# Field tiles of four fields that serve two items, and longer rings, in a recommender tower

**Trace summary.** One profiled execution on the slowest core, in us unless ns is written; L12 is line 12 of the kernel. 1 busy time (PEld: TensorE's weight loads), 2 busy tenths in 40 slices (PEclk: granted clock), 3 DMA queues, 4 the chain that ended last, 5 costly groups with the idle time before them and its releaser, 6 DMA issues.

```text
span 289.1 us, 2730 instructions; the slowest of 8 cores (279.2 to 289.1 us)
## 1 busy us (share of the span) xinstructions
PE 260.9 (90%) x866; PEld 162.5 (56%) x866; DVE 223.2 (77%) x210; ACT 160.2 (55%) x198; POOL 215.5 (75%) x133
## 2 busy tenths in 40 slices
PE   0999916999759999999999999999999999999997
PEld 0445603457445676567656755675567556755764
DVE  0357617599296999899989998999899989949520
ACT  4246421487226883688278827872787377627213
POOL 4776983099972998899889988998899349924800
PEclk9999985999979999999999999999999999996899
DMA  6849299996699859967995899489957999100000
GB/s 153 240 83 203 60 212 244 227 222 152 143 231 220 193 167 244 231 143 210 230 223 124 229 228 231 102 226 220 214 122 210 220 220 242 29 0 0 1 0 2
DMA packets 17697, 48.09 MB, mean 166 GB/s; under 512 B 3377, under 2 KB 9090, under 8 KB 14098
## 3 DMA queue, kind: packets, MB, share of 16 engines
q1 hardware_dynamic: 12850, 44.66, 66.9%
q10 hardware_dynamic: 2784, 2.72, 3.5%
q0 software_dynamic: 2048, 0.53, 2.0%
HBM read 47.14 MB, written 0.75 MB: 166 GB/s over the span
## 4 chain that ended last, share of the span: by engine, by line
POOL 42%; PE 27%; issue 23%; DVE 4%; ACT 2%; DMA 2%; ACTq 0%; POOLq 0%; DVEq 0%
POOL z_lo_P L364 28%; POOL emb L353 14%; PE psum L438 5%; PE psum L455 4%; PE psum L444 4%; PE psum L504 4%; PE psum L445 3%; DMA xrep<-w0b 2%; DVE z_cut L733 2%; PE psum L420 1%; PE psum L490 1%; PE psum L470 1%; PE psum L471 1%; ACT y L531 1%; DVE psum L733 1%
## 5 line engine op out<-in xcount | busy, mean ns | idle before, releaser
L364 POOL TENSOR_TENSOR z_lo_P<-z_cut,z_hi 128x1024 fp32r<-128x1024 f32 x64 | 151.8, 2400 | 37.5 <-ACT z_hi L602 37.3
L444 PE MATMUL psum<-z_hi,w_hi 128*128 128x512 f32 x192 | 82.4, 429 | 15.0 <-ACT z_hi L602 10.0
L602 ACT ACTIVATE z_hi<-z_cut 128x1024 fp32r<-128x1024 f32 x64 | 67.8, 1059 | 32.1 <-DVE z_cut L733 22.1
L445 PE MATMUL psum<-z_hi,w_lo 128*128 128x512 f32 x192 | 77.0, 401 | 0.0
L353 POOL DMA_INDIRECT emb<-table,index_sb x64 | 63.2, 988 | 17.7 <-issue 17.1
L733 DVE TENSOR_TENSOR z_cut<-xrep,psum 128x1024 f32<-128x1024 f32 x62 | 74.0, 1214 | 0.9 <-DMA xrep<-x_rows 0.9
L438 PE MATMUL psum<-z_whole,w_full 128*128 128x512 f32 x128 | 63.2, 618 | 0.4 <-issue 0.4
L444 PEld LDWEIGHTS psum<-z_hi,w_hi 128*128 128x128 f32 x192 | 36.9, 192 | 34.6 <-ACT z_hi L602 18.8
L733 DVE TENSOR_TENSOR z_whole<-xrep,psum 128x1024 f32<-128x1024 f32 x32 | 38.9, 1215 | 16.6 <-ACT psum L531 13.5
L455 PE MATMUL psum<-z_lo_P,w_hi 128*128 128x512 f32 x128 | 48.3, 459 | 2.6 <-POOL z_lo_P L364 2.5
L733 DVE TENSOR_TENSOR psum<-xrep,psum 128x1024 f32<-128x1024 f32 x32 | 39.2, 1224 | 4.4 <-DMA xrep<-x_rows 4.0
(11 more groups left out here) (62 smaller groups left out, 124.6 us busy)
## 6 DMA issues: line engine op xcount, KB each, us to landing
xrep<-x_rows SPq DMA_DIRECT2D x64, 512.0 KB, 18.2
z<-x_rows SPq DMA_DIRECT2D x14, 512.0 KB
x<-x_rows SPq DMA_DIRECT2D x7, 256.0 KB, 3.6
xrep<-w_cut ACTq DMA_DIRECT2D x2, 768.0 KB
emb<-table,index_sb POOLq DMA_INDIRECT x64
w_full<-w_whole ACTq DMA_DIRECT2D x1, 512.0 KB
x_rows<-emb SPq DMA_DIRECT2D x8, 64.0 KB, 1.5
wt_sb<-wt SPq DMA_DIRECT2D x2, 256.0 KB, 20.0
```

The costliest lines, as they stand in the source:

```text
L364: pool.tensor_tensor(z_lo["P"][:, slot(b, it, "P", LOW_RING["P"]), :, :], z_cut[:, slot(b, it, "P", CUT_RING), :, :], z_hi[:, slot(b, it, ...
L444: pe.matmul(acc, w_hi[:, w, m, :], z_hi[:, z, m, :], start=(first and m == 0), stop=False)
L445: mm = pe.matmul(acc, w_lo[:, w, m, :], z_hi[:, z, m, :], start=False, stop=(last and m == 1))
L602: act.activation(z_hi[:, slot(b, it, "DP", HIGH_RING), :, :], z, ACT.Copy).then_inc(hi_ready, 1)
```

**Starting point.**

- time of the profiled execution: 291.0 us
- its span, slowest core: 289.1 us
- spans of the 8 cores: 279.2 to 289.1 us
- mean granted TensorE clock of the slowest core: 0.965
- TensorE matmul, busy: 260.9 us (90%)
- VectorE, busy: 223.2 us (77%)
- GpSimd, busy: 215.5 us (75%)
- ScalarE, busy: 160.2 us (55%)
- DMA: 48.09 MB, mean 166 GB/s
- chain that ended last: GpSimd 42%, TensorE 27%, issue 23%

**Computes.**

```python
e = jnp.stack([tbl_0[ids[:, 0]], ...], axis=1)       # rows x 32 fields x 16
x0 = h = e
for i in range(3):                                   # _cin_forward
    z = (x0[:, :, None, :] * h[:, None, :, :]).reshape(B, F * G, E)
    y = relu(jnp.einsum('oc,bce->boe', Ws[i], z) + bs[i][None, :, None])   # 128 outputs
    if i != 2: x_keep, h = y[:, :64, :], y[:, 64:, :]
    else:      x_keep = y
    xs.append(x_keep)
z = jnp.sum(jnp.concatenate(xs, axis=1), axis=2)     # rows x 256
h = jnp.concatenate([z, dense_ctx], axis=1)
h = jnp.maximum(h @ W_top1 + b_top1, 0.0)            # 272 -> 512
h = jnp.maximum(h @ W_top2 + b_top2, 0.0)            # 512 -> 256
y = h @ W_top3
```

**Modification.** A field tile now holds four fields, each copied to 32 partitions, and there are 8 of them a block in place of 16. Items 0 to 3 of a layer multiply them by h as before (`h_same`), items 4 to 7 by h with its two halves of 32 rows exchanged (`h_turned`, four more ScalarE instructions a layer). The weights are ordered to match on the host. A block's tiles are 2 MB instead of 4 MB, loaded as 8 DMAs of 256 KB. The rings are longer. h of layers 1 and 2 share one bank. Block 0's items all use loaded tiles; the placing of its first two items by TensorE and the selectors for it are gone, and two matmuls are added to the row of them that runs ahead of the main loop. The first layer of the top network and the relus of the kept halves are at other places in the order.

```diff
-WHOLE_RING = 3
-CUT_RING = 4
-HIGH_RING = 4
-LOW_RING = {"D": 1, "P": 4}
+WHOLE_RING = 4
+CUT_RING = 6
+HIGH_RING = 6
+LOW_RING = {"D": 2, "P": 6}
...
-ACT_Y0 = 15
+ACT_Y0 = 5
+ACT_TURN = (-1, -1, 0, 1)
+ACT_Y1 = 10
...
-WARM_GAP = 2
-PE_TOP1 = 7
+WARM_GAP = 4
+PE_TOP1 = {7: (0, 1), 13: (2,)}
...
-        xrep = sb("xrep", [P, 2, KT, TOK])
+        xrep = sb("xrep", [P, 2, TILES, TOK])
...
-        h0, h1 = psum[:, 3, :], psum[:, 4, :]
+        h_same, h_turned = psum[:, 3, :], psum[:, 4, :]
...
             def load_rep(n, g):
-                runs = {} if n else {"max_dma_last_dim": 2048}
+                tiles = TILES // LOADS
                 if n >= 2:
-                    sp.wait_ge(z_ready, items_until(n - 2, ITEMS.index((2, 2 * g + 1))))
-                for half in range(2):
-                    first = half * KT + 4 * g
-                    fields = x_rows[n, first:first + 4, :].rearrange("(o k) t -> o (k t)", o=1)
-                    sp.dma_start(xrep[half * HALF:(half + 1) * HALF, n % 2, 4 * g:4 * g + 4, :]
+                    sp.wait_ge(z_ready, items_until(n - 2, ITEMS.index((2, MATES + (g + 1) * tiles // 2 - 1))))
+                for q in range(QUADS):
+                    first = q * TILES + g * tiles
+                    fields = x_rows[n, first:first + tiles, :].rearrange("(o k) t -> o (k t)", o=1)
+                    sp.dma_start(xrep[q * QUAD:(q + 1) * QUAD, n % 2, g * tiles:(g + 1) * tiles, :]
...
-            load_rep(0, 1)
-            load_rep(0, 2)
+            for g in range(LOADS):
+                load_rep(0, g)
             store_x(1)
             load_x4(1)
-            load_rep(0, 3)
             load_z0(1)
-            load_rep(0, 0)
...
+            def turn_h0(n, q):
+                if n and q == 0:
+                    act.wait_ge(z_ready, items_until(n - 1, L2_END))
+                rows = slice(HALF, HALF + QUAD) if q % 2 else slice(HALF + QUAD, P)
+                relu(h_turned[q * QUAD:(q + 1) * QUAD, :], acc0[rows, :], bias_sb[rows, 1:2]).then_inc(h0_turned, 1)
...
             def end_layer1(n):
                 layer_done(act, n, 1)
-                if n:
-                    act.wait_ge(z_ready, items_until(n - 1, L2_END))
-                relu(h1[0:HALF, :], acc1[0:HALF, :], bias_sb[0:HALF, 3:4])
-                relu(h1[HALF:P, :], acc1[0:HALF, :], bias_sb[0:HALF, 3:4]).then_inc(h1_ready, 1)
+                act.wait_ge(z_ready, items_until(n, L1_END))
+                relu(h_same[0:HALF, :], acc1[0:HALF, :], bias_sb[0:HALF, 3:4])
+                relu(h_same[HALF:P, :], acc1[0:HALF, :], bias_sb[0:HALF, 3:4]).then_inc(h1_ready, 1)
+                for q in range(QUADS):
+                    rows = slice(0, QUAD) if q % 2 else slice(QUAD, HALF)
+                    relu(h_turned[q * QUAD:(q + 1) * QUAD, :], acc1[rows, :], bias_sb[rows, 3:4]).then_inc(h1_turned, 1)
...
-                h = h0 if layer == 1 else h1
-                if placed:
-                    dve.tensor_tensor(z, h0_rows.unsqueeze(1).broadcast_to([P, 2, TOK]), rep_placed[p],
-                                      ALU.mult).then_inc(z_ready, 1)
-                    return
-                dve.tensor_tensor(z, xrep[:, b % 2, 2 * p:2 * p + 2, :],
+                h = h_same if p < MATES else h_turned
+                dve.tensor_tensor(z, xrep[:, b % 2, 2 * (p % MATES):2 * (p % MATES) + 2, :],
                                   h.unsqueeze(1).broadcast_to([P, 2, TOK]), ALU.mult).then_inc(z_ready, 1)
```

More of the change, by code:

```diff
@@ L45 @@
 PAIRS = KT // 2
+QUAD = 32
+QUADS = P // QUAD
+TILES = FIELDS // QUADS
+MATES = TILES // 2
+LOADS = 2
 SHIFTS = FIELDS // 2
@@ L180, in build @@
         spread_hi, spread_lo = z_hi[:, 1, 0, :], z_hi[:, 1, 1, :]
-        select_rep = z_hi[:, 3, 0, :].rearrange("p (k m) -> p k m", m=P)
-        rep_placed = [psum[:, 1:3, :], psum[:, 6:8, :]]
-        h0_rows = y2[:, :]
         emb_hi, emb_lo = z_hi[:, 2, 0, 0:WIDE], z_hi[:, 2, 0, WIDE:2 * WIDE]
-        top1_acc = [psum[:, bank, 0:CORE_ROWS] for bank in (0, 3, 5, 1)]
+        top1_acc = [psum[:, bank, 0:CORE_ROWS] for bank in (0, 5, 1, 3)]
         top2_acc = [psum[:, bank, 0:CORE_ROWS] for bank in (4, 6)]
@@ L200, in build @@
         select_ready, emb_cut, emb_low = sem("select_ready"), sem("emb_cut"), sem("emb_low")
-        group_placed, h0_rows_ready = sem("group_placed"), sem("h0_rows_ready")
         spread_ready, x4_placed, tile_placed = sem("spread_ready"), sem("x4_placed"), sem("tile_placed")
@@ L205, in build @@
         x4_ready, zsq_ready, z0_ready = sem("x4_ready"), sem("zsq_ready"), sem("z0_ready")
-        rep_loaded = [[sem(f"rep_loaded_{turn}_{g}") for g in range(KT // 4)] for turn in range(2)]
+        rep_loaded = [[sem(f"rep_loaded_{turn}_{g}") for g in range(LOADS)] for turn in range(2)]
         z_ready, hi_ready, hi_used = sem("z_ready"), sem("hi_ready"), sem("hi_used")
@@ L210, in build @@
         l0_done = sem("l0_done")
-        h0_ready, h1_ready = sem("h0_ready"), sem("h1_ready")
+        h0_ready, h0_turned = sem("h0_ready"), sem("h0_turned")
+        h1_ready, h1_turned = sem("h1_ready"), sem("h1_turned")
         y0_ready, y1_ready, y2_ready = sem("y0_ready"), sem("y1_ready"), sem("y2_ready")
@@ L312, in load_rep @@
             def load_rep(n, g):
-                runs = {} if n else {"max_dma_last_dim": 2048}
+                tiles = TILES // LOADS
                 if n >= 2:
-                    sp.wait_ge(z_ready, items_until(n - 2, ITEMS.index((2, 2 * g + 1))))
-                for half in range(2):
-                    first = half * KT + 4 * g
-                    fields = x_rows[n, first:first + 4, :].rearrange("(o k) t -> o (k t)", o=1)
-                    sp.dma_start(xrep[half * HALF:(half + 1) * HALF, n % 2, 4 * g:4 * g + 4, :]
+                    sp.wait_ge(z_ready, items_until(n - 2, ITEMS.index((2, MATES + (g + 1) * tiles // 2 - 1))))
[3 more added lines that the diff above has]
+                    sp.dma_start(xrep[q * QUAD:(q + 1) * QUAD, n % 2, g * tiles:(g + 1) * tiles, :]
                                  .rearrange("p k t -> p (k t)"),
-                                 fields.broadcast_to([HALF, 4 * TOK]), **runs).then_inc(rep_loaded[n % 2][g], 16)
+                                 fields.broadcast_to([QUAD, tiles * TOK])).then_inc(rep_loaded[n % 2][g], 16)
             sp.dma_start(ids_sb[:, :, :], index).then_inc(ids_loaded, 16)
@@ L326, in _ @@
             sp.wait_ge(x_stored[0], 16)
-            load_rep(0, 1)
-            load_rep(0, 2)
+            for g in range(LOADS):
+                load_rep(0, g)
             store_x(1)
             load_x4(1)
-            load_rep(0, 3)
             load_z0(1)
-            load_rep(0, 0)
             sp.wait_ge(w_lo_ready, 2)
             sp.wait_ge(w0_summed, 1)
-            for g in range(KT // 4):
+            for g in range(LOADS):
                 load_rep(1, g)
@@ L399, in place_fields @@
                     pe.matmul(bank, select[:, s, :], spread_lo, start=False, stop=True).then_inc(tile_placed, 1)
[L401 to L409, removed]
             def layer0(n):
                 if n:
+                    pe.wait_ge(y0_ready, n)
                     pe.wait_ge(z0_ready, KT0 - 2 + 2 * n)
@@ L457, in low_passes, with top1_kept @@
                 mm.then_inc(lo_used[kind], 1)
[L459 to L471, removed]
+            def top1_kept(m):
+                if m == 0:
+                    pe.wait_ge(top_loaded, 16 * 8)
+                    pe.wait_ge(y01_summed, BLOCKS - 1)
+                    pe.wait_ge(y0_ready, BLOCKS)
+                if m == 2:
+                    pe.wait_ge(y1_ready, BLOCKS)
+                if m == 3:
+                    pe.wait_ge(z_ready, items_until(STEPS - 1, ITEMS.index((2, MATES - 1))))
+                cols = bass.ts(m, P)
+                pe.matmul(top1_acc[m], wt1_sb[0:DENSE, 2, cols], dense_sb[:, :], start=True, stop=False)
+                pe.matmul(top1_acc[m][:, 0:EARLY], wt1_sb[:, 0, cols], cin01[:, 0:EARLY], start=False, stop=False)
             def top1_last():
@@ L506, in _ @@
             layer0(0)
-            place_group()
             for _ in range(WARM_GAP):
-                pe.matmul(h1, w0_sb[:, 0, :], w0_sb[:, 0:4, :].rearrange("p k c -> p (k c)"), start=True, stop=True)
+                pe.matmul(acc2, w0_sb[:, 0, :], w0_sb[:, 0:4, :].rearrange("p k c -> p (k c)"), start=True, stop=True)
             pe.wait_ge(w_whole_loaded, 16)
@@ L521, in _ @@
                         layer0(b + 1)
-                    if b == STEPS - 1 and it == PE_TOP1:
-                        top1_kept()
+                    for m in PE_TOP1.get(it, ()) if b == STEPS - 1 else ():
+                        top1_kept(m)
+            top1_kept(3)
             top1_last()
@@ L559, in end_h0 @@
                     if n:
-                        act.wait_ge(z_ready, items_until(n - 1, L1_END))
-                    relu(h0[HALF:P, :], acc0[HALF:P, :], bias_sb[HALF:P, 1:2])
-                else:
```

(45 more changed lines are left out.)

**Estimate beforehand.** The prediction took GpSimd to bound the kernel in steady state, at 28.75 us a block. Its terms summed as 291.5 - 8 - 3 - 2 - 2 + 2 = 278.5 us, range 270 to 287.

**After the run.** Change in run time: -3.6%.

The changed kernel takes 281.37 us (median of 5 runs, 280.07 to 283.22) against 292.68 us for the kernel before. The ratio is 0.9643, 95% interval 0.9577 to 0.9708: faster by 3.6%, and all 8 cores lie between 275.7 and 279.1 us in the profiled execution (before 279.2 to 289.1). Runs in which one die of the chip was held at a lower clock are left out of every ratio and every median from here on; without them the kernel before has its runs at 290.92 to 292.68 us, so that the ratio is a little nearer to 1 than that of the two medians above.

The account below looks back on a forecast made before the run.

Parts of the forecast that it names:

- the idle time at the start: Block 0 waits for field tiles by DMA; GpSimd stands idle 10.56 us up to 57.55 us, which can go.
- Block 0 gains 8 us and loses 1 to 2 at its beginning: Block 0: item 6 near 37 us, layer 2 near 46 us, 8 us off; start 1 to 2 us later without TensorE-placed items.
- Block 1 gains 3 us: Block 1: half the bytes to load, so its squares and layer boundary come sooner, estimate 3 us.
- Blocks 2 to 5 keep the pace of 28.75 us: Steady blocks: GpSimd's eight subtractions and eight gathers a block are untouched, so the pace stays 28.75 us.
- The turned rows cost 1 us in all exposed: ScalarE, all blocks: eight turned rows add 5.2 us a block; four precede the next high part; 1 us in all exposed.
- The other way that the prediction named: Layer boundaries: in-order ScalarE stretches each by 2.6 us, eight times, less 15 us of gains; 297 us; slower given 0.03.
- The deeper rings work through part of GpSimd's 8.88 us gap in the late blocks: Late blocks, where gathers are over: deeper rings may let GpSimd work through part of the 8.88 us gap, 2 us.
- The clock returns 2 us: TensorE's clock fell in the sixth and seventh slices and last blocks; without the long gap perhaps 2 us return.

**Why the prediction came true in the total, and which of its terms missed.**

The forecast was 278.5 us in a range of 270 to 287; 281.37 us was measured. The main cause of the gain is the one that it named, the idle time at the start: the halved transfers of field tiles take away waits for DMA in the first two blocks. Loading the field tiles of these two blocks twice, in a kernel otherwise changed but for the ring lengths, brought the time from 284.7 back to 293.3 us; doing the same in the six later blocks left it at 282.7 us. The halved transfers are worth 8 us and more, and all of that in blocks 0 and 1.

The sum started from 291.5 us, for which it gave no row; the median before was 292.68 us and the profiled execution 291.0. From the median its terms give 279.7 us.

Point by point:

- *Block 0 gains 8 us and loses 1 to 2 at its beginning.* Right, in mechanism and nearly in size. Item 6, VectorE's seventh product of a layer, was to come near 37 us; it came at 37.5 to 38.5 us on six of the eight cores, and at 40.8 us on the slowest one, where VectorE's squares for block 1 stood ahead of it and began at 40.1 us. The first product comes no later than before (25.3 against 25.8 us, medians of the cores), the third one 1.9 us later. Layer 2's low parts start 7.3 us sooner in the median of the cores (49.7 against 57.0 us) and 5.5 us sooner on the slowest ones, where the two terms make 6 to 7.
- *Block 1 gains 3 us.* Right in kind and too small for the slowest core, where it is 5.7 us; over the eight cores it is 0 to 7.4 us. The transfer that came late was not one of block 1's own field tiles. The two stores of block 2's rows, 64 and 32 KB, and behind them the load of its first operand tile, x, stood in line with 4 MB of field tiles, and the last store took 17 us to land; with 2 MB it takes 2. ScalarE then waited for x 3.0 to 5.8 us on five cores, whose block 1 took 32.0 to 36.6 us; on the three cores where it waited 0.7 us or less, the block took 29.1 to 29.4. After the change none waits, and each takes 29.2. The Trainium skill, in "DMA: Bandwidth & Descriptors", section "Issuing engines are not separate DMA queues", says that DMAs of the scalar, sync and gpsimd engines all run on the same 16 DMA engines and interleave. The traces agree: GpSimd's last gather for block 3 ends at 86.6 us before the change, with SyncE's loads under way (DMA share 1.0), and the store that waits for the gathers can be issued only 8.0 us later; after the change the two are at 81.1 and 82.4 us, with the DMA share near 0.1.
- *Blocks 2 to 5 keep the pace of 28.75 us, since the change touches neither GpSimd's subtractions nor its gathers.* This step failed. The pace became 29.2 us. GpSimd's own work stayed the same, but it no longer sets the pace: of the chain that ended last it is 6%, down from 42%. Before, GpSimd was the later one by only 0.8 us: in block 5 the first high part of layer 2 is done at 206.9 us, and GpSimd takes it up at 207.74; after the change it is done at 198.1 and taken up at 198.16. ScalarE's turned rows had used up the margin.
- *The turned rows cost 1 us in all exposed, because ScalarE is busy 55%.* This is the term that was mis-sized. With the four instructions replaced by one (which leaves out the exchange of the halves) the kernel took 277.9 us and the pace was 28.7 us again: the four cost 3.5 us more than one, where 1 us was put down for all of it. The other way that the prediction named, with all 2.6 us of a layer's four turned rows added to each block and 297 us in the end, was further off: ScalarE had stood idle for 1.7 us at that place, and the block became longer by 0.5 us. The 55% is an average over the span; behind a layer boundary ScalarE works with no gap of over 0.1 us from 193.1 to 208.5 us, and there each further instruction delays a high part. A ScalarE instruction on 32 partitions takes 645 ns and one on 128 takes 662, so four pieces cost nearly four times what one would. The Trainium skill, in "ScalarE: Activation LUTs", section "What ACT_TABLE_LOAD costs", puts an instruction on a 128-row tile, with the bias given by a pointer as here, at about 280 ns and 0.833 ns an element, 707 ns as an estimate at 512. The trace has 662 ns on 128 rows, a little less, and that value is the one used.
- *The deeper rings work through part of GpSimd's 8.88 us gap in the late blocks, 2 us.* This failed. The gap is 9.80 us after the change, with the long rings and with the old ring lengths alike. It is the wait of layer 2 for all of layer 1 with no gathers to fill it. With the old ring lengths the four blocks in the middle took 116.86 us against 116.87.
- *The clock returns 2 us.* Right in size, and for another reason. Moving two of the four early pieces of the top network out of the last block's layer boundary, alone in the kernel before, gained 0.6% (1.7 us) and kept the granted clock at 1.0 there, where it had fallen to 0.54 (in the changed kernel it still fell there on one core of eight). The prediction put the gain down to the gap at the start. There the clock was 0.50 to 0.61 from 40 to 52 us before, and 1.0 after, on the slowest cores; no run separates what this brought from the end of the wait itself.

The misses of the ring term and of the turned rows, 2 and 2.5 us too hopeful, were partly made up by block 1, 2.7 us too cautious. That the total came so near is in part luck.

What stays open: whether the long rings help the cores whose first blocks come late. With them the kernel took 281.4 and 282.2 us in two measurements, with the old lengths 284.7 and, with more bytes in the later blocks, 282.7 us. Behind the first low part of block 0's layer 2 they change nothing: from there on every core takes 226.9 to 227.2 us with either length, where no bytes are added. What the loss of the two items placed by TensorE costs was not measured by itself, nor were the new places of the relus.

**What to carry to other kernels.**

Bytes that nobody waits for still cost time when a small transfer on the path stands behind them: look for the wait of the small store and load at SyncE before the bandwidth is judged, and halve what fills the queue at the start, not in the steady blocks. Read all eight cores: here the same block took 29.1 us on one core and 36.6 on another, and the late item 6 of the slowest core was no rule for the other seven. Before work goes to an engine that is "55% busy", read its timeline behind the last layer boundary: what it does there without a gap is what an addition lengthens. Longer rings didn't help over a boundary at which everything has to be done.

**What the runs showed of the hardware.**

A ScalarE instruction takes nearly the same time on 32, 64 and 128 partitions: 645, 651 and 662 ns for 512 elements each, the last from the kernel with one turned instruction. Relus of 128 x 256 and 128 x 512 from PSUM into SBUF take 474 and 673 ns, which makes 0.78 ns an element and some 275 ns beside it.

TensorE's granted clock fell to one half (1.2 GHz, from 2.4) for some 6 us, in the last block of the kernel before, while the profile shows it busy without a gap (the ends of matmuls are modelled there). What ran ahead of the fall were 3.6 us of matmuls of the top network's first layer (from 259.07 us), on 16 x 256 and 128 x 224 operands. In the kernel before it fell so on 5 of 8 cores, and with half of these matmuls moved elsewhere on none. But that is not the whole cause: the changed kernel has them moved too, and there it fell behind the two pieces that are left on one core of eight, and on three of eight when it was measured again (0.58 to 0.70 from 252 to 256 us). The clock also fell early on in every profiled kernel, in one to three of the first twelve of the 40 slices. The timeline of TensorE, kernel before, the last of those pieces and the first matmuls behind them:

```profile
262.09 0.65 PE L471 MATMUL psum<-cin,wt_sb 128*128 128x224 f32 x2
262.67 1.19 PE L470 MATMUL psum<-dense_sb,wt_sb 16*128 16x256 f32 x2
263.78 1.11 PE L471 MATMUL psum<-cin,wt_sb 128*128 128x224 f32 x2
264.69 3.62 PE L438 MATMUL psum<-z_whole,w_full 128*128 128x512 f32 x4
```

The same pair of instructions takes 0.69 and 0.65 us at 2.4 GHz and 1.19 and 1.11 us at 1.2 GHz, and the four matmuls of a whole item 3.62 us, where they take 1.88 us elsewhere in that trace.
